# Flamingo gated block: another order of the activation loads, with each tensor's columns placed by itself

## The diff under test

The order of the tiles in the packed array, and the loads that cut it, come from one list. x runs two batches ahead of c, t comes with the load behind c, and both halves of w1 come after the load that ends with x7. There are eleven activation loads instead of nine; each consumer waits for the load that has its tile. The order of work on every engine is the same. The same bytes are moved.

```diff
+LOADS = ["x0", "x1", "c0", "c1 x2", "t0 x3", "t1 c2 x4", "t2 c3 x5", "t3 c4 x6", "t4 c5 x7", "t5 c6 t6", "c7 t7"]
...
-        x_at = [HDR, HDR + N] + [HDR + 3 * b * N for b in range(2, B)]
-        c_at = [HDR + 2 * N, HDR + 4 * N] + [HDR + (3 * b + 1) * N for b in range(2, B)]
+        tiles = " ".join(LOADS).split()
+        col_of = {name: HDR + i * N for i, name in enumerate(tiles)}
+        load_of = {name: i for i, names in enumerate(LOADS) for name in names.split()}
...
-            engine.wait_ge(b_in[min(b - 2, 4)], 16)
+        def wait_for(engine, name):
+            engine.wait_ge(acts_in[load_of[name]], 16)
...
-            load(HDR, HDR + N, x_in[0])
...
-            load(HDR + 15 * N, HDR + 18 * N, b_in[3])
+            load(0)
...
+            load(8)
             sp.dma_start(w1_sb[:, 0:HALF], w1[:, 0:HALF]).then_inc(w1_in[0], 16)
             sp.dma_start(w1_sb[:, HALF:WCOLS], w1[:, HALF:WCOLS]).then_inc(w1_in[1], 16)
-            load(HDR + 18 * N, HDR + 24 * N, b_in[4])
+            load(9)
+            load(10)
             sp.dma_start(w2_sb[:, :], w2).then_inc(w2_in, 16)
...
             def scale_cT(b):
-                if b < 2:
-                    act_e.wait_ge(c_in[1], 16)
-                else:
-                    batch_wait(act_e, b)
+                wait_for(act_e, f"t{b}")
...
             def stats_x(b):
+                wait_for(dve, f"x{b}")
...
             def scores(b):
+                wait_for(pe, f"c{b}")
+                if b >= 2:
                     pe.wait_ge(tanh_done, b - 1)
```

More of the change, by code:

```diff
@@ L65, in flamingo_gated_block @@
         gates = a_sb[:, 0:2]
-        x_at = [HDR, HDR + N] + [HDR + 3 * b * N for b in range(2, B)]
-        c_at = [HDR + 2 * N, HDR + 4 * N] + [HDR + (3 * b + 1) * N for b in range(2, B)]
+        tiles = " ".join(LOADS).split()
+        col_of = {name: HDR + i * N for i, name in enumerate(tiles)}
+        load_of = {name: i for i, names in enumerate(LOADS) for name in names.split()}
         def x_of(b):
-            return a_sb[:, x_at[b]:x_at[b] + N]
+            return a_sb[:, col_of[f"x{b}"]:col_of[f"x{b}"] + N]
         def c_of(b):
-            return a_sb[:, c_at[b]:c_at[b] + N]
+            return a_sb[:, col_of[f"c{b}"]:col_of[f"c{b}"] + N]
         def cT_of(b):
-            return a_sb[:, c_at[b] + N:c_at[b] + 2 * N]
+            return a_sb[:, col_of[f"t{b}"]:col_of[f"t{b}"] + N]
         def b1_of(j):
@@ L135, in flamingo_gated_block @@
         head_in = sem("head_in")
-        x_in = [sem(f"x_in{b}") for b in range(2)]
-        c_in = [sem(f"c_in{b}") for b in range(2)]
-        b_in = [sem(f"b_in{i}") for i in range(5)]
+        acts_in = [sem(f"acts_in{i}") for i in range(len(LOADS))]
         w1_in = [sem("w1_in0"), sem("w1_in1")]
@@ L160, in flamingo_gated_block @@
         out_dram = out.rearrange("b d n -> d b n")
-        def batch_wait(engine, b):
-            engine.wait_ge(b_in[min(b - 2, 4)], 16)
+        def wait_for(engine, name):
+            engine.wait_ge(acts_in[load_of[name]], 16)
         block = stack.enter_context(nc.Block())
@@ L169, in _, with load @@
         def _(sp):
-            def load(c0, c1, done):
-                sp.dma_start(a_sb[:, c0:c1], acts[:, c0:c1]).then_inc(done, 16)
-            load(HDR, HDR + N, x_in[0])
[L174 to L179, removed]
-            load(HDR + 15 * N, HDR + 18 * N, b_in[3])
+            def load(i):
+                names = LOADS[i].split()
+                cols = slice(col_of[names[0]], col_of[names[-1]] + N)
+                sp.dma_start(a_sb[:, cols], acts[:, cols]).then_inc(acts_in[i], 16)
+            load(0)
+            load(1)
+            load(2)
+            load(3)
+            load(4)
+            load(5)
+            load(6)
+            load(7)
+            load(8)
             sp.dma_start(w1_sb[:, 0:HALF], w1[:, 0:HALF]).then_inc(w1_in[0], 16)
             sp.dma_start(w1_sb[:, HALF:WCOLS], w1[:, HALF:WCOLS]).then_inc(w1_in[1], 16)
-            load(HDR + 18 * N, HDR + 24 * N, b_in[4])
+            load(9)
+            load(10)
             sp.dma_start(w2_sb[:, :], w2).then_inc(w2_in, 16)
@@ L682 @@
     head[:, 2:2 + F // P] = b1.reshape(F // P, P).T
-    ctxT = ctx.transpose(0, 2, 1).reshape(B, N // P, P, D).transpose(2, 0, 1, 3).reshape(P, B, N)
-    cols = [head, x[0], x[1]]
-    for b in range(2):
-        cols += [ctx[b], ctxT[:, b]]
-    for b in range(2, B):
-        cols += [x[b], ctx[b], ctxT[:, b]]
+    ctxT = ctx.transpose(0, 2, 1).reshape(B, N // P, P, D).transpose(0, 2, 1, 3).reshape(B, P, N)
+    source = {"x": x, "c": ctx, "t": ctxT}
+    cols = [head] + [source[name[0]][int(name[1])] for name in " ".join(LOADS).split()]
     w1_rows = w1.T.reshape(N // P, P, F // P, P).transpose(1, 2, 0, 3).reshape(P, -1)
```

## The program it belongs to

```python
def ln(x): return (x - mean(x, -1)) / sqrt(var(x, -1) + 1e-5)
# x, ctx: (8, 128, 256) f32; w1: (1024, 256); w2: (256, 1024)
s = sigmoid(einsum('bdn,bdm->bnm', ln(x), ctx) / sqrt(128))
x = x + tanh(g_xattn) * einsum('bvn,bnm->bvm', ctx, s)
w1q, w2q = bit_quant(w1), bit_quant(w2)   # ternary {-1,0,1}; threshold from the mean of |w|
h = gelu(ln(x) @ w1q.T + b1)
out = x + tanh(g_ffn) * (h @ w2q.T + b2)
```

## Baseline

| what | value |
|---|---|
| time, median of 3 runs | 62.48 us (62.22 to 64.01) |
| profiled execution: own time / span | 62.04 us / 60.1 us |
| TensorE matmul busy | 52.7 us (88% of the span) |
| ScalarE busy | 39.3 us (65%) |
| VectorE busy | 37.2 us (62%) |
| GpSimd busy | 36.0 us (60%) |
| granted TensorE clock | 1.0 of full speed |
| largest activation load (6 tiles, 768 KB), issue to landing | 9.4 us |

### Profiler output for the unedited kernel

One profiled execution on the slowest core, in us unless ns is written; L12 is line 12 of the kernel. 1 busy time (PEld: TensorE's weight loads), 2 busy tenths in 40 slices (PEclk: granted clock), 3 DMA queues, 4 the chain that ended last, 5 costly groups with the idle time before them and its releaser, 6 DMA issues.

```text
span 60.1 us, 1089 instructions
## 1 busy us (share of the span) xinstructions
PE 52.7 (88%) x349; PEld 45.9 (76%) x349; DVE 37.2 (62%) x81; ACT 39.3 (65%) x94; POOL 36.0 (60%) x64
## 2 busy tenths in 40 slices
PE   2999986999980996899999899999999999999920
PEld 0434745776850885899999799999999999999910
DVE  1074357891999399697979995738476408840330
ACT  2610791889319969989999929499989999200000
POOL 6047068889789989999998998999900000000000
PEclk9999999999999999999999999999999999999999
DMA  0879999999920000000000000002003100222012
GB/s 0 192 174 372 366 394 321 360 443 433 429 98 0 0 0 5 5 0 11 0 0 5 0 0 0 0 0 87 11 0 125 49 0 0 87 87 87 33 55 87
DMA packets 3029, 6.49 MB, mean 108 GB/s; under 512 B 464, under 2 KB 1872, under 8 KB 2896
## 3 DMA queue, kind: packets, MB, share of 16 engines
q1 hardware_dynamic: 2880, 6.42, 29.9%
q10 hardware_dynamic: 144, 0.01, 0.2%
HBM read 5.38 MB, written 1.05 MB: 107 GB/s over the span
## 4 chain that ended last, share of the span: by engine, by line
PE 40%; POOL 22%; DMA 16%; SPq 8%; DVE 6%; issue 4%; POOLq 0%; DVEq 0%
PE bank L612 26%; DMA a_sb<-in_acts 16%; PE bank L592 13%; POOL large L250 12%; SPq L171 6%; POOL q_sb L215 5%; POOL z_sb L244 3%; DVE w2q L446 2%; PE bank L579 1%; DVE stats L403 1%; DVE out_sb L465 1%; SPq L181 1%; SPq L182 1%; DVE x L415 1%; DVE mv L405 1%
## 5 line engine op out<-in xcount | busy, mean ns | idle before, releaser
L592 PE MATMUL bank<-zT_hi,w1q 128*128 128x256 f32 x64 | 16.1, 292 | 0.0
L612 PE MATMUL bank<-w2q,act_hi 128*128 128x256 f32 x64 | 15.7, 285 | 0.2 <-DVE x L415 0.2
L612 PE MATMUL bank<-w2q,act_lo 128*128 128x256 f32 x64 | 15.5, 283 | 0.0
L592 PE MATMUL bank<-zT_lo,w1q 128*128 128x256 f32 x64 | 15.4, 280 | 0.0
L341 ACT ACTIVATE act_hi<-bank,a_sb 128x256 fp32r<-128x256 f32 x32 | 13.9, 508 | 1.4 <-PE bank L592 1.2
L344 ACT ACTIVATE bank<-bank,a_sb 128x256 f32<-128x256 f32 x32 | 13.7, 494 | 0.0
L458 DVE TENSOR_TENSOR act_lo<-bank,act_hi 128x512 fp32r<-128x512 f32 x16 | 10.8, 684 | 4.3 <-ACT bank L344 4.1
L612 PEld LDWEIGHTS bank<-w2q,act_hi 128*128 128x128 f32 x64 | 12.1, 189 | 0.4 <-issue 0.4
L612 PEld LDWEIGHTS bank<-w2q,act_lo 128*128 128x128 f32 x64 | 12.1, 190 | 0.0
L592 PEld LDWEIGHTS bank<-zT_hi,w1q 128*128 128x128 f32 x64 | 12.1, 188 | 0.1
L592 PEld LDWEIGHTS bank<-zT_lo,w1q 128*128 128x128 f32 x64 | 12.1, 188 | 0.1
(11 more groups left out here) (42 smaller groups left out, 59.5 us busy)
## 6 DMA issues: line engine op xcount, KB each, us to landing
a_sb<-in_acts SPq DMA_DIRECT2D x5, 384.0 KB, 5.3
w_sb<-in_w SPq DMA_DIRECT2D x1, 1152.0 KB, 11.4
w_sb<-in_w SPq DMA_DIRECT2D x2, 512.0 KB, 7.6
out_x<-out_sb SPq DMA_DIRECT2D x8, 128.0 KB, 1.7
a_sb<-in_acts SPq DMA_DIRECT2D x1, 768.0 KB, 9.4
a_sb<-in_acts SPq DMA_DIRECT2D x3, 128.0 KB, 2.5
a_sb<-in_acts ACTq DMA_DIRECT2D x1, 8.0 KB, 2.7
```

Source lines behind the costliest of these rows:

```text
L592: mm = nc.tensor.matmul(bank_of(f"U{u}")[:, i * n:(i + 1) * n], w1q[:, j, c, :], part[:, c, a * D:e * D], start=(c == 0 and k == 0), stop= ...
L612: mm = nc.tensor.matmul(o_ps[b % 2][:, 0:N], part[:, first_unit[g] + u, col:col + D], w2q[:, j, :], start=(j == 0 and k == 0), stop=(j == ...
```

## Timing with the edit

New time over old: 1.0254, so slower.

The changed kernel takes 63.97 us (median of 4 runs, 63.49 to 63.99) against 62.35 us (62.09 to 64.01) before: ratio 1.0254, 95% interval 1.0219 to 1.0288. It is slower by 1.6 us, that is, by over 2%. The profiled execution took 63.99 us with a span of 62.0 us. Its mean granted TensorE clock is 0.972; it was 1.0 in the profile before, and all four runs of the changed kernel have 0.972 or 0.973.

What follows compares the result with a forecast made beforehand. TensorE was taken to bound the second half, running almost without a gap from 24.24 us. GpSimd's lateness behind VectorE's w1 passes moves that start 0.8 us, to near 25.0, with no slack behind: 63.2 us, range 61.9 to 64.3.

Steps and rivals of the forecast that it cites:

- t5 lands two tiles ahead of the old end, at 14.45 us, and blocks ScalarE until then: ScalarE ahead of w1's first abs_sum: t5 there at about 14.45 us, copy 0.40, so the sum starts at 14.85, not 12.06.
- VectorE's masks of w1 start at 19.1 instead of 17.41: VectorE: two sums with tanh 3.0 us, mean 0.4, threshold to mask 0.9; masks start about 19.1, passes end at 21.6.
- ScalarE's old wait for w2 absorbs the lag, it ends 0.2 us late: ScalarE up to w2's sums: its old 2.28 us wait for w2 absorbs the lag, leaving it 0.2 us later behind w2.
- GpSimd stands still behind VectorE's passes, and the second transposes wait for z3, near 25.0 instead of 24.24: GpSimd resumes at 21.6 us instead of 20.8, z3 meets ternary(0, 1), and TensorE's dense stretch starts 0.8 us later.
- The sum: 0.8 us later, 63.2 us, most likely within 2%: Whole kernel: the 0.8 us later dense stretch finds no slack behind it; 63.2 us, chance of within 2% 0.67.
- the wait for z3: TensorE's second transposes: z3, made by GpSimd beside ternary(0, 1), holds their start until near 25.0 us, 0.8 us later.
- came early as was wanted: Activation loads: x6 and x7 come at about 11 us instead of 15.06; q6 and q7 then lose their 3.14 us on GpSimd.

## Review

### Why the kernel became slower, and what the forecast missed

The main cause: t5, the transposed context of batch 5, now comes behind both halves of the weights w1, but ScalarE's fixed list has its copy ahead of the first sum of |w1|. ScalarE waited 3.57 us for it; the first sum started at 15.70 us instead of 12.06, and TensorE idled 3.20 us ahead of the second product of batch 3 and soon after ran at half its clock, from about 18.9 to 22.3 us. With only t5 put ahead of w1 and all else of the new order kept, the kernel took 62.0 us, 0.9924 of the kernel before (0.9886 to 0.9963). With only t5 put behind w1 in the old order the ratio was 1.0245 (1.0139 to 1.0351), from two runs of 63.85 and 64.0 us, and the trace of the first has the same long wait (2.86 us) and the same fall of the clock; two more runs took 65.42 and 65.18 us, with a still lower mean clock, 0.946 instead of 0.972. The loss of 1.6 us has two parts:

- **Lateness, about 0.6 us.** With filler matmuls in the idle stretch, and so the clock kept, the changed kernel took 63.08 us against 62.46 before; by the interval of the ratio the difference is 0.1 to 1.1 us.
- **TensorE's clock, about 0.9 us.** TensorE took up work at 17.37 us at full clock; the granted clock fell at about 18.9 us and was 0.50 until about 22.3, that is, 1.2 GHz instead of 2.4. Four score matmuls took 1.67 us instead of 0.86, four of the second product 1.72 instead of 0.87. The filler took this away: 63.97 to 63.08 us. The two were measured beside different runs of the kernel before (62.35 and 62.46 us), but the intervals of their ratios, 1.0219 to 1.0288 and 1.0023 to 1.0182, do not meet. The Trainium skill, TensorE: Matmul & The Clock Gate, Part 1, says that the clock is gated by how busy TensorE has been, with half rate as the state of rest; the trace agrees, 0.50 behind an idle stretch and 1.0 in the same place once that was filled.

The forecast, point by point:

- *t5 lands two tiles ahead of the old end, at 14.45 us, and blocks ScalarE until then.* The mechanism was right, the size was not. ScalarE got it at 15.29, since the transfers themselves became slower: w2, with the same bytes ahead of it, landed at 18.7 instead of 17.8. (The first half of w1 landed at 13.05 instead of 11.95, but it also has one tile more ahead of it.)
- *VectorE's masks of w1 start at 19.1 instead of 17.41.* They started at 19.82; the 0.7 us is the lateness of t5 handed on.
- *ScalarE's old wait for w2 absorbs the lag, it ends 0.2 us late.* This failed, already as a sum: a first sum 2.79 us late (14.85 instead of 12.06), less a wait of 2.28 us, leaves 0.5 and not 0.2. It also took w2 to land as before. After the idle stretch the scores of batch 5 ran at the lower clock, the tanh of batch 5 waited for them and started at 20.50 instead of 18.91. With the clock kept it started at 19.98, so 1.07 of the 1.59 us was lateness, and the rest the clock's. Most of that lateness is there without a late t5: with t5 back ahead of w1 the same tanh started at 19.66, 0.75 late, behind a w2 that landed at 18.6.
- *GpSimd stands still behind VectorE's passes, and the second transposes wait for z3, near 25.0 instead of 24.24.* (z2 and z3 are the normalized rows of batches 2 and 3 that TensorE transposes there.) In the changed kernel this was not what held. GpSimd's three small operations ahead of z2 got through beside the passes, drawn out, and were done at 22.96. Then z2 and z3 took 1.10 us instead of 2.06, because the late TensorE gave VectorE the threshold of w2 late: its next ternary pass began at 24.98 instead of 22.38 and no longer met them. So z3 was ready at 24.17, as before, and the transposes started at 26.37 behind TensorE's own work. With the clock kept they started at 25.44 and waited for z3. So the wait for z3 is right for the kernel without its clock loss, and covered by a larger term in the kernel as it is.
- *The sum: 0.8 us later, 63.2 us, most likely within 2%.* The range held 63.97, but slower by over 2%, which came, had a chance of 0.27, and the sum lacked its largest term. The step that failed is the silent one that TensorE's matmuls behind the wait cost what they cost before. The forecast had the tanh of batch 3 2.8 us late and never asked what TensorE would do in the meantime, nor at what clock it would come back. Without that term the kernel took 63.08 us, close to the forecast. That 63.97 lies in the range is in part luck: the wait for z3 that the range was built on did not set the time.

How near the kernel before was to that loss could be seen only in its many runs: 3 of 13, and 2 of 13 in a later set, had a mean clock of 0.972, with 62.59 to 63.8 us. With only ScalarE's copy of t5 moved behind the tanh of batch 4, three runs of four fell to 0.970 to 0.972 (63.66 to 63.87 us); the trace, of the other run (61.78 us), has no wait of TensorE over 2 us in the middle of the kernel. With eight filler matmuls added in its longest wait, of 1.99 us, the clock stayed at 0.994 or more in ten runs. So the fall does not need ScalarE held up by the late t5. Which stretch starts it in those runs stays open: no trace was taken of one, and the two kernels were not run side by side.

Last, x6 and x7, the inputs of batches 6 and 7, came early as was wanted. GpSimd's q6 and q7, made from them, took 1.10 us together instead of 3.14, because VectorE's passes over w1 no longer met them. In the changed kernel that would have come without the early inputs, since the passes began at 19.82 instead of 17.41 (in the old order with t5 late the two took 1.09 us). What the early inputs do shows with t5 ahead of w1: the passes began at 17.34, q6 and q7 started at 16.18 and still took 1.10 us. The Trainium skill, GPSIMD Engine Reference, Key points, states that GpSimd shares its SBUF interfaces with VectorE and suffers from instructions in a 2-port mode or with two SBUF inputs; the trace agrees, with GpSimd's operations drawn out only beside VectorE's masks and ternary passes.

### What to carry to other kernels

When loads are sorted by time of need, the need is that of the first entry that waits in a fixed list: a copy early in ScalarE's list made t5 more urgent than w1, though its product came much later. When a wait of TensorE grows, add up two things, the lateness and the clock at which TensorE runs once it is back; matmuls of no use in the wait can tell the two apart. Look at the clock of many runs, not at that of one profile, before calling a kernel safe.

### What the hardware showed

- More loads for the same bytes: eleven activation loads instead of nine, 3,317 packets instead of 3,029, and w2 landed 0.9 us later. The rate between 5 and 8 us was 323 GB/s instead of 373. It repeats: in the five traces with eleven loads the rate there was 296 to 341 GB/s and w2 landed at 18.4 to 18.9 us, in the two with nine it was 364 and 373 and w2 landed at 17.8. Whether the number of loads, their row length or w2's own later issue (7.51 instead of 6.41 us) does it was not tried.
- Beside VectorE's two masks and ternary pass, GpSimd's three operations on 2 elements a partition took 0.60, 0.58 and 1.74 us, one for each pass and each ending 0.05 to 0.6 us behind the end of one; the same three took 0.19, 0.19 and 0.71 us elsewhere in that trace. Small work is held up by such passes as large work is: it began at 19.99 us and was done at 22.96.
- In five traces GpSimd's first mask of w2 and VectorE's second ternary pass of w1 started within 0.02 us of each other, and one of the two was longer by about a microsecond, not always the same one: the mask took 4.80 us and the pass 1.28 or 1.29 in the changed kernel, with t5 ahead of w1 and with the copy moved; 3.71 and 2.17 in the old order with t5 late and with the copy moved and filler.
- The granted clock is still 1.0 when TensorE takes up work again after 3.20 us of waiting, and falls some 1.5 us later (0.8 us in the old order with t5 late, after 2.86 us of waiting). The slow matmuls are not those right behind the wait: the four of batch 3's second product took 1.14 us, as at full clock; in the old order with t5 late they took 1.33.
